# A graph layer and an LSTM on one core: turns 16 to 20 among the last blocks, and the last three blocks' own order

### Which function is being tuned?

```python
x = x + gnn(layernorm(x), src, dst, weight, bias)      # 3125 nodes x 256, 53125 edges
x = x + lstm(layernorm(x)[None], ...)[0]
def gnn(x, src, dst, weight, bias):
    h = x @ weight + bias
    agg = segment_sum(h[src], dst)
    return agg / maximum(degree, 1)
def lstm(x, ...):                                       # 3125 steps, one after the other
    def step(h, c):
        i, f, o = sigmoid(x_t @ U + b + h @ V), ...     # f is not used
        g = tanh(x_t @ U_c + b_c + h @ V_c)
        c = h * c + i * g
        h = o * tanh(c)
```

### Which lines change?

Turns 16 to 20 are done like turns 1 to 15, and each part of turns 17 to 20 has its own pair (j, i) in LAST_TURNS. The last three blocks have their own places for finish, norm, turning and copying, the last three batches of gates theirs, and the units of batches 13 and 14 alternate between bank 4 and bank 6. The loop over blocks is two blocks' worth of windows shorter behind the last block. set_bits stands behind the turning of the last block. The Newton steps for the root are seven GpSimd operations in place of twelve. The diff, without repeated edits in the general path:

```diff
@@ -23,7 +23,7 @@
 
 STEPS = 25
 FIRST_GROUP = 1
-HIDDEN = 15
+HIDDEN = 20
 ROUGH = 28
 
 STATE_TOL = 2.0 ** -18
@@ -213,12 +213,11 @@
         ps_count = [bank[2], bank[3], bank[4]]
         ps_sum = [bank[0], bank[1]]
         ps_zT = bank[5]
-        ps_gates = bank[6]
         ps_early = bank[7]
 
         ps_g = [bank[0], bank[1]]
-        ps_x = [bank[6], bank[7]]
-        ps_out = bank[2:5]
+        ps_x = [bank[2], bank[3]]
+        ps_out = [bank[4], bank[6], bank[7]]
         ps_one = bank[5]
 
         EDGES_FIRST = 4
@@ -380,9 +379,22 @@
         PRODUCTS = [(0, 0), (1, 0), (0, 1)]
 
 
-        LAG = 4
+        LAG = 2
         SUM_AFTER = WINDOWS + 3
         FINISH_AT, NORM_AT, TURN_AT, HIGH_AT, LOW_AT = (17, 2), (10, 3), (8, 3), (12, 3), (1, 4)
+
+
+        LAST_AT = {FINISH_AT: ((24, 17), (25, 5), (26, 4)), NORM_AT: ((25, 1), (25, 15), (26, 9)),
+                   TURN_AT: ((25, 3), (25, 21), (26, 14)), HIGH_AT: ((25, 3), (25, 22), (26, 16)),
+                   LOW_AT: ((25, 7), (25, 23), (26, 17))}
+
+        def block_at(j, i, place):
+
+            last = LAST_AT[place]
+            if (j, i) in last:
+                return BLOCKS - len(last) + last.index((j, i))
+            b = j - place[1]
+            return b if i == place[0] and 0 <= b < BLOCKS - len(last) else None
         ROUND = 3.0 * 2.0 ** 22
         BATCHES = [(RUN * g + b, min(RUN * g + b + TB, RUN * (g + 1))) for g in range(GROUPS_S)
                    for b in range(0, RUN, TB)]
@@ -396,17 +408,48 @@
             k = next(k for k, e in enumerate(OUT_ENDS) if i < e)
             return j * len(OUT_ENDS) + k, i - OUT_STARTS[k], i == OUT_ENDS[k] - 1
 
-        def gates_at(j, i):
-
+
+        LAST_GATES = {12: ((24, 20), (25, 1), (25, 7)), 13: ((26, 4), (26, 6), (26, 10)),
+                      14: ((26, 16), (26, 20), (26, 23))}
+        LAST_GATES_OUT = {12: ((24, 23), (25, 4), (25, 10)), 13: ((26, 6), (26, 8), (26, 14)),
+                          14: ((26, 18), (26, 21), (26, 24))}
+
+        def gates_at(j, i, out=False):
+
+            last = LAST_GATES_OUT if out else LAST_GATES
             return [(b, (j0, j1), u) for b, (j0, j1) in enumerate(BATCHES) for u in range(UNITS)
-                    if (j, i) == divmod((j1 + 2) * WINDOWS + 20 + 6 * u, WINDOWS)]
-
-        def early_turn(j, i, at_i, behind=0):
-
-            t = j - behind - 3 - RUN
-            return t if i == at_i and 1 <= t <= HIDDEN else 0
-        E_SEED, E_PRODUCTS, E_GATE, E_OUT, E_OUT_GATE, E_TANH = 1, 4, 8, 12, 15, 19
-        E_CELL, E_STATE = (21, 0), (9, 1)
+                    if (j, i) == (last[b][u] if b in last else
+                                  divmod((j1 + 2) * WINDOWS + 20 + 6 * u + (3 if out else 0), WINDOWS))]
+
+
+        E_SEED, E_PRODUCTS, E_GATE, E_OUT, E_OUT_GATE, E_TANH, E_CELL, E_STATE = 1, 4, 8, 12, 15, 19, 21, WINDOWS + 9
+        LAST_TURNS = {(16, E_STATE): (25, 0)}
+        for at_e, windows in ((E_SEED, ((25, 1), (25, 15), (26, 5), (26, 15))),
+                              (E_PRODUCTS, ((25, 4), (25, 20), (26, 8), (26, 18))),
+                              (E_GATE, ((25, 5), (25, 21), (26, 9), (26, 19))),
+                              (E_OUT, ((25, 11), (26, 3), (26, 11), (26, 21))),
+                              (E_OUT_GATE, ((25, 12), (26, 3), (26, 12), (26, 22))),
+                              (E_TANH, ((25, 13), (26, 4), (26, 13), (26, 23))),
+                              (E_CELL, ((25, 6), (25, 22), (26, 10), (26, 20))),
+                              (E_STATE, ((25, 14), (26, 5), (26, 14), (26, 24)))):
+            for n, window in enumerate(windows):
+                LAST_TURNS[17 + n, at_e] = window
+
+        def early_turn(j, i, part):
+
+            for t in range(1, HIDDEN + 1):
+                if (j, i) == LAST_TURNS.get((t, part), divmod((t + 3 + RUN) * WINDOWS + part, WINDOWS)):
+                    return t
+            return 0
+
+        def early_cols(t):
+
+            n = CHUNKS - 1 if ends_round(t) else CHUNKS
+            return slice(0, n), slice(CHUNKS - n, CHUNKS)
+
+        def gates_bank(unit):
+
+            return bank[4] if unit >= 13 * UNITS and unit < 15 * UNITS and unit % 2 == 0 else bank[6]
 
         def tiles_of(eng, one):
             one(0, 0)
@@ -544,14 +587,14 @@
                     ins.then_inc(root_seq, 1)
                     pool.wait_ge(root_seq, roots[0])
                 pool.wait_ge(guess_ready, turn + 1)
-                for n in range(3):
-                    link(nc.gpsimd.tensor_tensor(t, y, y, ALU.mult))
-                    link(nc.gpsimd.tensor_tensor(t, t, v, ALU.mult))
-                    link(nc.gpsimd.tensor_scalar(t, t, -0.5, 1.5, ALU.mult, ALU.add))
-                    last = nc.gpsimd.tensor_tensor(y, y, t, ALU.mult)
-                    if n < 2:
-                        link(last)
-                last.then_inc(root_ready, 1)
+
+
+                for three in (3.0, 12.0):
+                    link(nc.gpsimd.tensor_scalar(t, y, v, y, ALU.mult, ALU.mult))
+                    link(nc.gpsimd.tensor_scalar(y, t, -three, y, ALU.add, ALU.mult))
+                link(nc.gpsimd.tensor_scalar(t, y, v, y, ALU.mult, ALU.mult))
+                link(nc.gpsimd.tensor_scalar(t, t, -0.5 / 4096.0, 1.5 / 16.0, ALU.mult, ALU.add))
+                nc.gpsimd.tensor_tensor(y, y, t, ALU.mult).then_inc(root_ready, 1)
 
             def early_old_part(t):
 
@@ -710,7 +753,8 @@
                     m = tile % MT
                     nc.scalar.activation(
                         gx[:, RUN * s:RUN * (s + 1), m, ROWS * k:ROWS * (k + n)],
-                        ps_gates[:, half * TB * NB:half * TB * NB + n * NB].rearrange("p (i r) -> p r i", r=RUN),
+                        gates_bank(tile // 2)[:, half * TB * NB:half * TB * NB + n * NB].rearrange(
+                            "p (i r) -> p r i", r=RUN),
                         ACT.Identity, bias=gb[:, m // HH, m % HH:m % HH + 1],
                         scale=gx_scale[:, 0:1]).then_inc(gx_ready, 1)
                     tile += 1
@@ -736,8 +780,9 @@
                                      ACT.Tanh, scale=w_unscale[:, 2:3]).then_inc(e_gate, 1)
 
             def early_tanh(t):
+                of, to = early_cols(t)
                 act.wait_ge(e_c, t)
-                nc.scalar.activation(tc_w, c_st[:, c_after(t), :, :], ACT.Tanh, scale=0.5).then_inc(e_tc, 1)
+                nc.scalar.activation(tc_w[:, :, of], c_st[:, c_after(t), :, to], ACT.Tanh, scale=0.5).then_inc(e_tc, 1)
 
             act.wait_ge(consts, 7)
             for j in range(BLOCKS + LAG):
@@ -819,6 +864,7 @@
                                      scale=0.5).then_inc(tc_ready[q], 1)
 
             act.wait_ge(bits_set, 1)
+            act.wait_ge(gx_ready, MT * len(BATCHES))
             for q in range(2):
                 seed_ig(q, slot_of(HIDDEN + 1))
             for t in range(HIDDEN + 1, DONE + 1):
@@ -962,13 +1008,16 @@
                 pe.wait_ge(z2T_ready, turned)
                 if tile == 0:
                     pe.wait_ge(uv_split, 3)
-                if tile >= 1:
-                    pe.wait_ge(gx_ready, tile)
+                at_unit = tile // 2
+                if tile >= 2:
+                    pe.wait_ge(gx_ready, tile - (2 if gates_bank(at_unit) is not gates_bank(at_unit - 1) else 0))
+                if at_unit == 13 * UNITS + 1:
+                    pe.wait_ge(counted, BLOCKS * len(OUT_ENDS))
                 parts = [(d, w_part, z_part) for w_part, z_part in PRODUCTS for d in range(DH)]
                 for half in range(2):
                     m = tile % MT
                     for n, (d, w_part, z_part) in enumerate(parts):
-                        mm = nc.tensor.matmul(ps_gates[:, half * TB * NB:half * TB * NB + n_blocks * NB],
+                        mm = nc.tensor.matmul(gates_bank(at_unit)[:, half * TB * NB:half * TB * NB + n_blocks * NB],
                                               U16[:, w_part, d, m * P:(m + 1) * P],
                                               z2T[:, buf, z_part, d, 0:n_blocks, :].rearrange("p s k -> p (s k)"),
                                               start=(n == 0), stop=(n == len(parts) - 1))
@@ -989,6 +1038,13 @@
                                               V16[:, 0, d, m * P:(m + 1) * P], h16[:, 0, d, :], start=False,
                                               stop=(d == HH - 1), skip_group_check=True)
                 mm.then_inc(e_ps, 1)
+
+            def set_bits():
+                for q, (c0, c1) in enumerate(COLS):
+                    for to, m in ((ps_g[q], 2 * HH), (ps_x[q], HH)):
+                        mm = nc.tensor.matmul(to[:, 0:m * (c1 - c0)], V16[:, 0, 0, 0:P],
+                                              V16[:, 0, 0, 0:m * (c1 - c0)], start=True, stop=True)
+                mm.then_inc(bits_set, 1)
 
             pe.wait_ge(keys_ready, 1)
             pe.wait_ge(line_ready, BLOCKS)
@@ -1026,20 +1082,17 @@
                         mm = sums(t, s)
```

(77 more changed lines are left out.)

### Where does the old version spend its time?

How to read it: one execution, slowest core, us unless ns; L and a number is a source line. 1 busy time by engine, 2 the same in 40 slices (tenths; PEclk the granted TensorE clock), 3 DMA queues, 4 the chain that set the end, 5 groups by cost and what they waited for, 6 DMA issues and landing times.

```text
span 591.8 us, 16043 instructions
## 1 busy us (share of the span) xinstructions
PE 439.5 (74%) x6285; PEld 379.8 (64%) x6285; DVE 411.3 (70%) x1151; ACT 362.0 (61%) x976; POOL 224.0 (38%) x537
## 2 busy tenths in 40 slices
PE   1019882887998999999999996545677777777760
PEld 1007661776887889888988985444667666666650
DVE  0295769977966777786877752277777777777872
ACT  0025651454656768677777852488788888777750
POOL 5113000034334435555454523022466555555530
PEclk9998895798999999999999998655799999999995
DMA  7431003300000010000001001000000000011102
GB/s 185 141 111 44 2 16 103 100 2 1 17 30 1 1 45 3 1 24 22 2 1 45 2 1 45 1 1 2 3 3 3 4 2 3 4 45 47 35 17 89
DMA packets 17321, 17.81 MB, mean 30 GB/s; under 512 B 2294, under 2 KB 16889, under 8 KB 17239
## 3 DMA queue, kind: packets, MB, share of 16 engines
q1 hardware_dynamic: 12935, 13.03, 6.8%
q10 hardware_dynamic: 2864, 1.97, 1.3%
q0 software_dynamic: 1440, 1.71, 1.1%
HBM read 7.08 MB, written 9.61 MB: 28 GB/s over the span
## 4 chain that ended last, share of the span: by engine, by line
PE 45%; DVE 31%; ACT 11%; issue 6%; SPq 3%; DMA 1%; POOL 1%; DVEq 0%; ACTq 0%
PE bank L971 10%; PE bank L943 9%; PE bank L945 9%; DVE c_st L1503 7%; DVE ig L1497 6%; DVE h L1508 5%; ACT tc L818 5%; PE bank L1005 4%; PE bank L932 4%; SPq L447 3%; PE bank L1050 3%; DVE h_flat L1508 3%; ACT gx L711 3%; DVE hots L1434 2%; PE bank L988 2%
## 5 line engine op out<-in xcount | busy, mean ns | idle before, releaser
L1050 PE MATMUL bank<-h,V 128*128 128x63 f16 (+1 forms) x3336 | 130.7, 197 | 55.6 <-DVE h L1508 51.8
L943 PE MATMUL bank<-h_flat,counts 125*128 125x257 f16 x625 | 171.6, 277 | 0.0
L945 PE MATMUL bank<-h_flat,counts 125*128 125x256 f16 x625 | 169.7, 274 | 0.0
L1050 PEld LDWEIGHTS bank<-h,V 128*128 128x128 f16 x3336 | 117.3, 100 | 70.6 <-issue 44.5
L752 ACT ACTIVATE counts<-bank 125x500 f16<-125x500 f32 (+1 forms) x175 | 97.2, 556 | 95.2 <-PE bank L1005 93.9
L1005 PE MATMUL bank<-hots 128*128 128x125 f16 x625 | 137.1, 226 | 17.6 <-DVE hots L1434 17.6
L1434 DVE TENSOR_TENSOR hots<-iota,kp 128x1024 f16<-128x1024 f16 x157 | 104.9, 698 | 0.1
L1005 PEld LDWEIGHTS bank<-hots 128*128 128x128 f16 x625 | 60.7, 99 | 29.2 <-DVE far_f L1377 12.5
L548 POOL TENSOR_TENSOR newton<-rstd 125x1 f32<-125x1 f32 x75 | 27.2, 363 | 116.0 <-DVE rstd L1394 105.1
L971 PE MATMUL bank<-z2T,U 128*128 128x250 f16 (+1 forms) x540 | 60.5, 264 | 13.3 <-ACT gx L711 7.3
L575 POOL TENSOR_TENSOR h<-h_flat,h 128x126 f16<-128x126 f32 x82 | 41.7, 508 | 67.3 <-DVE h_flat L1508 67.3
(11 more groups left out here) (149 smaller groups left out, 636.0 us busy)
## 6 DMA issues: line engine op xcount, KB each, us to landing
h_dram<-h_flat SPq DMA_DIRECT2D x1, 3137.2 KB
x_sb<-in_x_dram SPq DMA_DIRECT2D x25, 125.0 KB
x_dram<-x_sb SPq DMA_DIRECT2D x5, 625.0 KB
out_dram<-x_sb SPq DMA_DIRECT2D x20, 125.0 KB
out_dram<-x_sb SPq DMA_DIRECT2D x5, 75.0 KB
gx<-in_L_gnn_weight_dram ACTq DMA_DIRECT2D x1, 256.0 KB, 4.7
gx<-in_L_ffn_U_i_dram ACTq DMA_DIRECT2D x1, 256.0 KB, 7.1
gx<-in_L_ffn_V_i_dram ACTq DMA_DIRECT2D x1, 256.0 KB, 7.5
```

The source lines that it names most:

```text
L943: nc.tensor.matmul(ps_sum[turn % 2][:, 0:D + 1], counts[:, turn % 2, s, :], line[:, s, D:2 * D + 1], start=(s == 0), stop=False, skip_grou ...
L945: return nc.tensor.matmul(ps_sum[turn % 2][:, 0:D], counts[:, turn % 2, s, :], line[:, s, 0:D], start=False, stop=(s == BLOCKS - 1), skip_ ...
L1050: mm = nc.tensor.matmul(to[:, (m - m0) * n:(m - m0 + 1) * n], V16[:, v_part, d, m * P:(m + 1) * P], h16[:, h_part, d, c0:c1], start=False, ...
```

### How long did it take before?

| what | us |
|---|---|
| median of 3 runs | 594.93 (594.37 to 595.94) |
| the profiled execution, its time and its span | 593.6 and 591.8 |
| TensorE, VectorE, ScalarE busy in the span | 439.5, 411.3, 362.0 |
| products of one hidden turn, 8 and then 4 matmuls (at 322.79 and 327.26) | 0.61 and 0.39 |
| end of the last ScalarE copy of gates (L711, start 378.52, 0.80) | 379.32 |

### What was expected?

From the last sums to the first behind turn the kernel was taken to wait on one serial chain. Removing 22.1 us (14.8 turns, about 5 turning, 1.3 root, about 1 bits_set) and adding 4.5 took 594.9 to 577.3 us, range 572.5 to 582.5.

### Did it help?

The kernel now needs 2.8% less time.

The changed kernel takes 577.67 us (median, 576.53 to 578.71), the kernel before 594.65 in the same comparison (592.76 to 595.94): a ratio of 0.9717, 95% interval 0.9684 to 0.9749. The profiled execution took 576.53 us with a span of 574.7; both spans differ by 17.1 us.

A forecast was written before the change was run, and what follows sets the result against it.

The forecast's parts named there:

- the full 14.8 leave the end's path: Behind the last sums: moving turns 16 to 20 into and beside the tail removes 14.8 us from the end's path.
- The total, 577.3: Whole kernel: net gain 22.1 - 4.5 = 17.6 us, so 594.9 goes to 577.3 us, range 572.5 to 582.5.
- the side: Whole kernel: faster by over 0.3% chance 0.96, within 0.3% 0.02, slower by over 0.3% 0.02.
- the rival in which four turns stay exposed at 20 us: Ahead of the last gates: four early turns fully exposed, sums 3 us late, time about 596; no chance of its own.
- The turning of the last block comes about 5 us sooner after the sums: Tail: two banks and an earlier batch 13 let block 24's ready z be turned about 5 us sooner.
- The root in seven operations saves 1.3 us: Root in the tail: twelve operations take 3.2 us, seven at the same 0.27 pace take 1.9, so 1.3 less.
- The end of the sums slips by 2.5 us: Before the sums' end: products of turns 16, 17 and half of 18, plus queue waiting, delay the sums some 2.5 us.
- Turns 19 and 20 cost 2 us in sharing ScalarE and TensorE with the last turning: Tail: the last turning's copy stands behind turn 19's tanh, which needs GpSimd's product behind the root; about 2 us.
- The old bits_set wait, about 1 us: End of the tail: the old bits_set wait of about 1 us goes.
- The turns behind keep their pace, and turn 21 starts near 378: Behind the blocks: turn 21 starts near 378 and the 50 rough and full turns behind it keep their pace.
- the two costs: Added time: sums delayed some 2.5 us, and turns 19 and 20 sharing engines with the last turning about 2 us.

### Why the prediction held, and which of its terms did not

**The main cause is the five moved turns.** Turns 16 to 20 cost 14.8 us behind the blocks, with TensorE half busy. (Own places: the windows that the change gives to the last three blocks, their gates and turns 16 to 20; common places: those that follow from the rule for all other blocks. The tail: the stretch from the end of the sums to the first products behind the blocks. Turn 29 is the first full turn. The turning is TensorE's transposing of z, the normalised block; its high part is copied out by ScalarE, the small remainder, the low part, is made by VectorE, and the gates need both. The root is the one of the norm, made on GpSimd. bits_set marks the matmul that writes each bank once before the turns behind the blocks.) With the five turns hidden, at common places, with one bank and the twelve-operation root, the kernel took 579.84 us, 2.4% less than before (ratio 0.9764), where the whole change takes 577.67 us, 2.8% less (0.9717). That kernel also keeps the early bits_set. The trace shows why the turns were nearly free there: the tail was 21.4 us without them and 21.8 with them, since each engine idled in it (ScalarE was busy 6.6 us of 21.4). Ahead of the end of the sums their price was 1.5 us of TensorE time. The prediction said that the full 14.8 leave the end's path; that was right.

**The total, 577.3, was right against 577.67**, and so was the side; the rival in which four turns stay exposed at 20 us did not come about. (Its chain of about 5 us goes over four engines and not five; for turn 19 in the tail it took 4.6 us from the first products to the state.) Part of that closeness is luck, as the terms show:

- *The turning of the last block comes about 5 us sooner after the sums, and 1.3 more by the root: 6.3.* The distance from sums to turning shrank by 5.9 us, from 11.5 to 5.7. The size was right, the reason only in part. With one bank and the own places it is 6.9, so the two banks give 1.2 of it. Most of the rest is the start and the clock: the first unit of batch 13 now stands right behind the sums, where before it waited for its low part and started 2.5 us after them, and the second and third unit take 1.5 us each at the full clock, where before they took 2.66 each at 0.50, 2.4 us together. The turning now waits only for z. And the early turning does not set the end once the turns are hidden: with 20 turns at the common places the turning is 3.7 us later after the sums, yet the kernel takes 577.41 us.
- *The root in seven operations saves 1.3 us, at the old pace of 0.27 an operation.* It went from 3.2 to 2.6 us, 0.6 less. In the last block the three operations that read two columns of scalars take 0.35 to 0.44 us, and the next starts 0.43 to 0.54 after; the two that read one take 0.27, with the next 0.37 after; the plain ones take 0.19, with the next 0.28 after. Fewer operations, but not at the same pace.
- *The end of the sums slips by 2.5 us, from the products of the added turns and some waiting.* This step failed: it slipped by 4.9. TensorE's waits are 2.4 us of it, and they are not the turns': with 15 hidden turns and the own places they are as long. The change moved the norm of block 22 up to the window in which the low part of block 21 is made; the norm waits for GpSimd's root and the low part behind it, on which TensorE waits. The other 2.5 us are the added products, as the prediction had them. With the norm of block 22 and the state of turn 16 put behind the low part, the kernel took 574.39 us in place of 577.67, and turn 21 started 2.4 us earlier in the trace.
- *Turns 19 and 20 cost 2 us in sharing ScalarE and TensorE with the last turning.* This one failed in size too. From the turning to the last copy of gates it is 9.2 us after, and 4.9 with 15 hidden turns: 4.3 us. The path was the predicted one: the copy of the turned block, at 372.42, stands on ScalarE behind turn 19's tanh (370.70 to 371.11), and also behind two copies of gates and the seed of turn 20, while the turning was at 369.87.
- *The old bits_set wait, about 1 us.* The gap from the last copy of gates to the first products went from 1.35 to 0.54 us, 0.8 less.
- *The turns behind keep their pace, and turn 21 starts near 378.* It started at 379.58, 15.9 us earlier than before. Another 0.7 us came by turn 29 and 0.5 behind it.

So the two costs were too small by 4.7 us together. The gains that the prediction left out are 4.9: the stretch from the turning to the last copy of gates, 8.5 us before, had shrunk to 4.9 by itself, 3.7 less, which the turns took back, and 1.2 came behind the start of turn 21. The two errors cancel, and that is why the total came out right.

**The prediction also had the overlap of its two parts too small.** It added a shorter tail to the moved turns and charged 2 us for their sharing. They are two uses of the same idle time, and the shorter the tail, the more the turns cost in it: hiding five turns made the tail 0.4 us longer where it was 21.4, 3.3 longer where the two banks, the short root and the early bits_set had made it 14.1, and 4.6 longer where the own places had made it 10.7. At the start of turn 29 in the traces, the shorter tail alone (15 hidden turns, all else of the change) is worth 8.3 us, the turns alone 13.2, both together 16.6 and not 21.5 (the early bits_set, at most the 0.8 above, is in both parts); in the times the three ratios are 0.9829, 0.9764 and 0.9717.

**What the other parts of the change are worth.** The times show no gain from the own places as they stand: 577.41 us without them and 577.67 with them (95% intervals of the ratios 0.9639 to 0.9770 and 0.9684 to 0.9749), and at 15 turns 585.83 and 584.58 in separate comparisons. What they save behind the sums they lose ahead of them by the misplaced norm: with norm and state behind the low part they are worth 1.8 us over the common places in the traces (19.0 and 17.2 less than before), which the intervals of the times do not separate. The two banks, taken out alone with the own places kept, cost 0.8 us in the trace and nothing in the times (577.29).

What stays open: the short root was not taken out alone, so its share of the time is known only as 0.6 us of the chain in one block of the trace; the banks and the root together, at the common places, are worth about 4 us in the trace (84.7 against 80.6 us from the finish of block 20 to turn 29), and these two were not told apart there. Nor was the early bits_set taken out.

### What carries over to other kernels?

Work off the critical path is first looked for in the idle time of a serial tail; shortening that tail and filling it are two claims on one budget (8.3 and 13.2 us alone, 16.6 together), so price the second with the first in place. When an operation is moved up in an in-order queue, look at what stands behind it: a norm moved ahead of the 0.4 us low part made TensorE wait 1.95 us (1.53 in the kernel with 15 hidden turns), more than the products of one added turn cost, 1.0. A chain that is made shorter in one link is worth reading once more from its far end, since here an early turning ended in a copy that stood behind another turn's tanh, two copies of gates and a seed.

### What did the runs show of the hardware?

TensorE's clock in the tail rose with the change, and this comes in the main from the shorter tail and not from the work filled into it. The mean granted clock between the sums and the first products behind them is 0.69 before and 0.89 after; before, TensorE idled 9.5 us of 21.4 there, and after 4.9 of 15.4. With the five turns filled into a tail of the old length it is 0.77. With the shorter tail and no turn filled in (15 hidden turns) it is 1.00, and with the turns, the own places and one bank 1.00 too. Each of these is one traced execution. These are the windows of the three, in this order (length, busy and count of TensorE, of its weight loads, VectorE, ScalarE, GpSimd, TensorE clock, DMA share, GB/s):

```profile
361.10:382.90 21.80, 13.81 (x119) 10.56 (x117) 7.01 (x21) 12.81 (x30) 4.03 (x15) 0.77 0.09 30
```

```profile
361.20:371.90 10.70, 7.16 (x81) 5.80 (x78) 3.16 (x13) 6.13 (x15) 2.74 (x9) 1.00 0.17 60
```

```profile
364.60:380.50 15.90, 9.17 (x109) 7.45 (x106) 6.36 (x23) 11.14 (x27) 4.03 (x11) 1.00 0.12 42
```

The first 24 products behind the blocks took 1.44 us before, 0.88 after, and 0.88 too with 15 hidden turns. After the change the first gates of turns 21 and 22 are 2.52 us apart, those of the later rough turns 2.90. After two turns the clock is at the slow level again:

```profile
380.00:385.00 5.00, 1.66 (x45) 1.39 (x42) 3.87 (x15) 4.65 (x16) 1.06 (x3) 0.86 0.00 0
385.00:389.00 4.00, 2.52 (x48) 2.38 (x45) 2.87 (x11) 3.03 (x11) 1.41 (x4) 0.50 0.00 0
```

The 0.50 is the lower of the two levels of 1.2 and 2.4 GHz. The Trainium skill, "TensorE: Matmul & The Clock Gate", Part 1, has the clock gate set by how busy the array has been; these rows agree: ahead of the fall TensorE worked 0.88 and then 1.14 us in turns of 2.5 and 2.9 us.

One GpSimd operation on a single column takes very different times. The same fused operation of the root, while VectorE makes one-hot rows and while it idles, in the kernel after:

```profile
338.61 1.41 POOL L595 TENSOR_SCALAR newton<-rstd,var_eps 125x1 f32<-125x1 f32 x1
338.69 1.28 DVE L1485 TENSOR_TENSOR hots<-iota,kp 128x1024 f16<-128x1024 f16 x2
...
368.19 0.35 POOL L595 TENSOR_SCALAR newton<-rstd,var_eps 125x1 f32<-125x1 f32 x1
```

The Trainium skill, "GPSIMD Engine Reference", Key points, says that GpSimd shares its SBUF interfaces with VectorE and contends with those of its instructions that have two SBUF inputs, as the one-hot rows' (iota, kp) has; 1.41 against 0.35 us agrees. Over all 25 blocks, most of which stand beside one-hot rows, seven operations in place of twelve took the root's busy time on GpSimd down only from 99.5 to 91.9 us.
